# Three moves of loads around the end of the first projection of a quantised gated layer

### What is the reference?

```python
def bit_linear(x, w, b):
    gamma_x = jnp.clip(jnp.max(jnp.abs(x), axis=-1, keepdims=True), 1e-05, None)
    scale_x = 127.0 / gamma_x
    x_dq = jnp.clip(jnp.round(x * scale_x), -128.0, 127.0) / scale_x
    gamma_w = jnp.clip(jnp.mean(jnp.abs(w)), 1e-05, None)
    w_dq = jnp.clip(jnp.round(w / gamma_w), -1.0, 1.0) * gamma_w
    return jnp.einsum('bsd,hd->bsh', x_dq, w_dq) + b      # straight-through terms left out

x = layernorm(u + (butterfly(u @ W_b_rank @ W_b_state) @ W_c_rank @ W_c_model + D_vec * u))
gate = silu(bit_linear(x, gate_w, gate_b))                # 2048 -> 8192
val = bit_linear(x, val_w, val_b)                         # 2048 -> 8192
out = layernorm(x + bit_linear(gate * val, out_w, out_b)) # 8192 -> 2048
```

### What does the change do?

In the jobs, the fetch of a parked gate is issued right behind the store of h, ahead of the weight load and the output-weight load of the same turn. The raws of the first group get eight buffers: the four of before and four more in `oqb`, which the output weights have left by then. The eight first loads are issued by ScalarE three and two jobs before the last one, where four were issued in the last. To keep the second half of the first group off `oqb`, its home `A22` moves from buffer 6 to 7, and raw 16 waits for the last stores of h. Two of the four first loads of x for the residual (`load_x1`) move ahead of the last job, and the other two from product 1 to product 3. VectorE scales raws 1 to 7, where it scaled 1 to 5, before it computes the scales of tokens 512 to 2047, and has done 12, where it had done 10, before it takes these scales out of PSUM.

```diff
+N0 = 32
+def hs_slot(r):
+    return r % (2 * NHS) if r < N0 else r % NHS
+def hs_turn(r):
+    return sum(hs_slot(x) == hs_slot(r) for x in range(r + 1))
+def hs_last(r):
+    return max([x for x in range(r) if hs_slot(x) == hs_slot(r)], default=-1)
...
-HOME = [dict(A11=0, A12=1, S2=2, S1=3, A21=4, S3=4, S4=5, A22=6, F=7)]
+HOME = [dict(A11=0, A12=1, S2=2, S1=3, A21=4, S3=4, S4=5, A22=7, F=6)]
...
+    hs += [oqb[i // 2][:, i % 2 * 4:(i % 2 + 1) * 4, :]
+           .rearrange("p q d -> p (q d)").bitcast(F32)
+           .rearrange("p (k t) -> p k t", t=512) for i in range(NHS)]
...
             if j >= NA and JOBS[j - 1][0] == V_:
                 store_h(v_due)
                 v_due += 1
+            if j >= NA and JOBS[j][0] == G_ and JOBS[j][1] < 2 * NA:
+                load_sg(JOBS[j][1] - NA)
             if j + 7 < NJ:
                 load_w(j + 7)
...
-            if j >= NA and JOBS[j][0] == G_ and JOBS[j][1] < 2 * NA:
-                load_sg(JOBS[j][1] - NA)
             if j == NJ - 2:
...
                 load_ow(2)
+                e.wait_ge(v_wq, NJ)
+                load_x1(0)
+                load_x1(1)
...
-                    if g == 0 and p == 0 and c == 2:
+                    if g == 0 and p == 2 and c < 2:
                         e.wait_ge(v_shrow, 2)
-                    if g == 0 and p == 0 and c >= 2:
-                        load_x1(2 * c - 4)
-                        load_x1(2 * c - 3)
+                        load_x1(2 + c)
...
-        for step in FIRST[1:6]:
+        for step in FIRST[1:8]:
             make(step)
         e.wait_ge(p_mt, 2)
         scales(4, NT, pset[1])
-        for step in FIRST[6:10]:
+        for step in FIRST[8:12]:
             make(step)
...
             if r == 0:
                 e.wait_ge(p_job, NJ)
+            if r == N0 // 2:
+                e.wait_ge(st_h[0], 16 * (NH // 2))
+                e.wait_ge(st_h[1], 16 * (NH // 2))
...
-            if r >= 1 and r - 1 + NHS < len(RAWS):
+            if 1 <= r <= N0 - 2 * NHS:
+                load_hs(r - 1 + 2 * NHS)
+            if N0 - NHS < r <= len(RAWS) - NHS:
                 load_hs(r - 1 + NHS)
...
             elif j == NJ - 1:
-                e.wait_ge(v_wq, NJ)
-                for r in range(NHS):
-                    load_hs(r)
...
+            if j == NJ - 4:
+                e.wait_ge(v_wq, NJ - 2)
+                for r in range(NHS):
+                    load_hs(r)
+            if j == NJ - 3:
+                for r in range(NHS, 2 * NHS):
+                    load_hs(r)
```

More of the change, by code:

```diff
@@ L283, in build_program @@
     d_ow = sems("d_ow", NOW)
-    d_hs = sems("d_hs", NHS)
+    d_hs = sems("d_hs", 2 * NHS)
     d_x1 = sems("d_x1", NZ)
@@ L1023, in scale_h @@
             g, half, i = RAWS[r]
-            e.wait_ge(d_hs[r % NHS], slot_count(r, NHS))
-            e.tensor_tensor(hs[r % NHS].bitcast(I32), hs[r % NHS],
+            x = hs[hs_slot(r)]
+            e.wait_ge(d_hs[hs_slot(r)], 16 * hs_turn(r))
+            e.tensor_tensor(x.bitcast(I32), x,
                             shrow[:, g * 512:(g + 1) * 512].unsqueeze(1)
@@ L1108, in dve @@
         take_shrow(4, NT, pset[1])
-        for step in FIRST[10:26]:
+        for step in FIRST[12:26]:
             make(step)
@@ L1207, in load_hs @@
                     e.wait_ge(st_h[x], 16 * ((done + 1 - x) // 2))
-            if r >= NHS:
-                e.wait_ge(a_hq, r - NHS + 1)
-            e.dma_start(hs[r % NHS],
+            if hs_last(r) >= 0:
+                e.wait_ge(a_hq, hs_last(r) + 1)
+            if r in (NHS, NHS + 2):
+                e.wait_ge(st_oq[(r - NHS) // 2], 16 * (NH // 4))
+            e.dma_start(hs[hs_slot(r)],
                         h_scr[k:k + 2, :, g * 512:(g + 1) * 512]
                         .rearrange("k p t -> p k t")
-                        ).then_inc(d_hs[r % NHS], 16)
+                        ).then_inc(d_hs[hs_slot(r)], 16)
         def round_h(r):
@@ L1219, in round_h @@
                 e.wait_ge(p_job, NJ)
-            x = hs[r % NHS].bitcast(I32)
+            if r == N0 // 2:
+                e.wait_ge(st_h[0], 16 * (NH // 2))
+                e.wait_ge(st_h[1], 16 * (NH // 2))
+            x = hs[hs_slot(r)].bitcast(I32)
             for n in range(2):
```

### What did one profiled run look like?

The page is one execution under the profiler, slowest core; times in us unless marked ns, Lnnn a source line. Parts: engine busy times, 40 slices in busy tenths (PEclk is TensorE's granted clock), DMA queues, the critical chain, the costliest instruction groups (busy, mean ns, idle before and its releaser), DMA issues.

```text
span 3013.6 us, 32774 instructions; the slowest of 8 cores (2997.5 to 3013.6 us)
## 1 busy us (share of the span) xinstructions
PE 2825.6 (94%) x12748; PEld 1291.0 (43%) x12748; DVE 1472.3 (49%) x1178; ACT 1259.7 (42%) x1126; POOL 72.5 (2%) x20
## 2 busy tenths in 40 slices
PE   6778699999999999999999999999869989989998
PEld 2344344444444444444444444444324434434443
DVE  4555522222354444444587778888554433433311
ACT  3666665655444444444344443454223312222101
POOL 0222200000000000000000000000000000000000
PEclk7777699999999999999999999999989999999999
DMA  7999899998776777776698897996689898787754
GB/s 243 318 314 321 287 328 325 332 327 267 257 256 239 253 248 258 246 258 245 206 297 283 295 311 256 310 303 235 203 278 287 264 294 261 247 280 236 255 173 153
DMA packets 238664, 809.85 MB, mean 269 GB/s; under 512 B 14128, under 2 KB 129136, under 8 KB 166128
## 3 DMA queue, kind: packets, MB, share of 16 engines
q1 hardware_dynamic: 203696, 740.65, 74.3%
q10 hardware_dynamic: 34816, 67.12, 7.3%
HBM read 648.33 MB, written 159.38 MB: 268 GB/s over the span
## 4 chain that ended last, share of the span: by engine, by line
PE 74%; DMA 13%; DVE 5%; DVEq 2%; issue 2%; SPq 1%; ACT 1%; POOL 1%; ACTq 0%; POOLq 0%
PE pA L681 25%; PE pB L681 25%; PE pA L717 11%; PE pB L717 11%; DMA wst<-gw 4%; DMA park<-sg_scr 3%; DMA wst<-h_scr 2%; DMA os<-ow 2%; DMA os<-oq_scr 1%; DVEq L888 1%; DMA out<-zb 1%; PE pB L574 1%; POOL park L1307 1%; DVE oqb L875 1%; DVE oqb L884 1%
## 5 line engine op out<-in xcount | busy, mean ns | idle before, releaser
L681 PE MATMUL pB<-X,wq 128*128 128x512 bf16 x4096 | 896.5, 379 | 8.9 <-DVE sg L934 8.2
L681 PE MATMUL pA<-X,wq 128*128 128x512 bf16 x4096 | 895.8, 379 | 8.9 <-DVE sg L934 4.6
L681 PEld LDWEIGHTS pA<-X,wq 128*128 128x128 bf16 x4096 | 400.9, 98 | 493.6 <-issue 12.7
L681 PEld LDWEIGHTS pB<-X,wq 128*128 128x128 bf16 x4096 | 400.7, 98 | 493.8 <-issue 12.6
L1222 ACT ACTIVATE hq<-wst 128x512 f16<-128x512 int32 x256 | 145.9, 621 | 404.0 <-DVE wst L1025 400.8
L717 PE MATMUL pB<-os,hq 128*128 128x512 fp8e4 x1216 | 276.9, 388 | 31.7 <-ACT hq L1222 24.9
L1264 ACT ACTIVATE habs<-hb 128x2048 f32<-128x2048 f32 x63 | 120.2, 1907 | 393.2 <-DVE hmax L906 215.8
L717 PE MATMUL pA<-os,hq 128*128 128x512 fp8e4 x1184 | 264.6, 383 | 16.4 <-ACT hq L1222 11.1
L1185 ACT ACTIVATE wst<-wst,cols 128x2048 int32<-128x2048 f32 x128 | 254.2, 1987 | 3.6 <-DVEq L866 2.5
L1198 ACT ACTIVATE os<-os,cols 128x2048 int32<-128x2048 f32 x64 | 128.0, 2002 | 270.7 <-DMA os<-ow 270.7
L1025 DVE TENSOR_TENSOR wst<-wst,park 128x1024 int32<-128x1024 f32 x128 | 153.3, 1223 | 163.1 <-DMA wst<-h_scr 161.7
(11 more groups left out here) (138 smaller groups left out, 1844.1 us busy)
## 6 DMA issues: line engine op xcount, KB each, us to landing
os<-ow SPq DMA_DIRECT2D x128, 1024.0 KB, 10.6
wst<-gw SPq DMA_DIRECT2D x124, 1024.0 KB, 11.7
os<-oq_scr SPq DMA_DIRECT2D x75, 1024.0 KB, 7.6
wst<-vw SPq DMA_DIRECT2D x64, 1024.0 KB, 9.2
h_scr<-hb SPq DMA_DIRECT2D x64, 1024.0 KB, 10.7
wst<-h_scr ACTq DMA_DIRECT2D x128, 512.0 KB, 7.0
owb<-oq_scr SPq DMA_DIRECT2D x37, 1024.0 KB, 7.5
oqb<-vw SPq DMA_DIRECT2D x32, 1024.0 KB, 13.9
```

Source lines behind the costliest of these rows:

```text
L681: mm = e.matmul(ps[:, n * 512:(n + 1) * 512], wq[j % NWQ][:, k, :], X[:, k, n * 512:(n + 1) * 512], start=(k == 0), stop=(k == NK - 1))
```

### How long did it take before?

| | |
|---|---|
| median of 3 runs | 3028.03 us (3023.63 to 3029.57) |
| profiled execution | 3015.13 us, span of its slowest core 3013.6 us |
| spans of the 8 cores | 2997.5 to 3013.6 us |
| PE busy | 2825.6 us (94%) |
| DVE busy / ACT busy | 1472.3 us (49%) / 1259.7 us (42%) |
| DMA | 809.85 MB, mean 269 GB/s |

### What was expected?

The prediction took DMA transfers to bound the turn from the last job through the first two products, with a VectorE floor close by. It summed 3028 - 36 (turn) - 6 (parked gate) = 2986 us, range 2974 to 3004 us.

### Faster or slower?

Run time went down by 1.4%.

The changed kernel takes 2982.72 us, the median of its four runs; the ratio to the kernel before is 0.9862, with a 95% interval of 0.9840 to 0.9884. Of the 3028.03 us of the kernel before, that ratio takes away about 42 us (35 to 48 by the interval). The time is near the forecast of 2986 us. The profiled execution of after took 2984.41 us, that of before 3015.13 us, some 13 us under the median of before, so the two traces differ by less than the timed runs.

The account below looks back on a forecast made before the run.

Parts of the forecast that it names:

- The turn is lost time on the path, with DMA the resource to fill: Last job to end of product 2: 106.2 us against 55.3 needed, 51 us lost, DMA full in the middle.
- 22 MB at 300 to 328 GB/s make a turn of 70 us, a gain of 36: In the first two products: 22 MB left to move take 67 us at 328 GB/s, 73 at 300; put at 70.
- Moving the loads of x takes 4.2 MB out of the turn: In the first two products: all four loads of x (4.2 MB) leave, two earlier and two later.
- Later products keep their pace: After the first two products: no change of pace, so no term in the forecast time.
- a floor of 60 us: VectorE in the first two products: 31 scalings, six sums, token scales and evictions estimated at 60 us.
- The parked gate gives TensorE 5 to 8 us: In the jobs: an earlier gate fetch removes most waits for VectorE's evictions, giving 5 to 8 us; 6 in the sum.
- The strongest way to a loss: Turn and jobs: stalls stay, output weights delayed, weight loads cost jobs 10 us; about 3038 us, chance of slower 0.05.

### Why was the prediction right?

The direction and the size held: 2986 us was forecast, with 2974 to 3004 as the range, and 2982.72 us was measured. The main cause is that the turn, the stretch from the last job of the gate and value projections to the end of the first two products of the last projection, fell from 108.4 to 76.3 us on the mean of the cores. With up to eight loads of h (512 KB each) in flight instead of four and the loads of x (1 MB each) moved out, TensorE waited 8.0 us there for rounded h, where it had waited 36.2; it now waits 4.8 us for output weights. With four buffers for h in place of eight, and all else kept, the turn took 96.9 us and the whole kernel 3004 us.

That the sum came out so close is partly luck. It foretold 36 us for the turn and 6 for the parked gate, 42 in all; the stages gave 32.1 and 11.3 us and lost 4.4 in products 3 and 4, 39.0 in all. Errors of 3.9 too much, 5.3 too little and 4.4 left out nearly cancel.

- **The turn is lost time on the path, with DMA the resource to fill.** Right. Two products need 55.3 us at full clock and took 108.4. After the change DMA works at 0.97 and 305 GB/s through the turn, where it worked at 0.84 and 265. The granted clock in the turn rose from 0.84 to 0.93 as TensorE paused less, and its busy time fell by 8.8 us for the same matmuls.
- **22 MB at 300 to 328 GB/s make a turn of 70 us, a gain of 36.** The turn became 76.3 us, a gain of 32.1; 76.3 us at 305 GB/s are 23.2 MB, so the bytes were slightly too kind, and so was the rate of 314 GB/s that 22 MB in 70 us imply. The weaker step was to take the length from the bytes. DMA had been full in the middle 35 us only. With four buffers instead of eight, only 2.1 MB more belonged to the turn, worth 7 us, and it grew by 20.6 with DMA at 0.80. With four of the loads of h asked for late but all eight buffers kept (on another chip), the bytes of the turn were the same 2.1 MB more and it grew by 7.3 us, so the other 13.3 are the depth. With eight loads of output weights halved, 4.2 MB less in all, it shrank by 5.8, with DMA at 0.91. In these runs bytes set the turn only while enough loads were in flight and VectorE kept freeing buffers.
- **Moving the loads of x takes 4.2 MB out of the turn.** Right, and worth 15.0 us there (91.3 us with them put back). But two of them went to the third product.
- **Later products keep their pace.** This step failed. Products 3 and 4 took 60.2 us instead of 55.8, and 55.3 with the loads of x in their old place. With two of them moved there, TensorE waits 2.3 us for output weights and 1.1 us for a sum by VectorE, where it had no wait. So the move of the loads of x is worth 10.1 us by stages and not 15.0; the whole kernel showed about 5, within the noise of either.
- **VectorE's order.** I left it out of the sum except as a floor of 60 us. With VectorE scaling two loads of h fewer ahead of the scales of the later tokens, as in the kernel before, the turn was 5.9 us longer, so it belonged in the sum.
- **The parked gate gives TensorE 5 to 8 us.** Mis-sized: with the fetch put back the jobs took 12.7 us more (1786.3 against 1773.6), and the two traces give 11.3. I had added TensorE's waits for VectorE's evictions on one core, 10.6 us, and discounted them, without a row that called for it. All of them went: 8.8 us on the mean of the cores. What I left out is the lower granted clock behind one or two of the waits on each core, 2.1 us on the mean: behind a wait of 4.82 us the granted clock was 0.53 over 3.5 us, and 64 matmuls took 15.61 us instead of 13.98.
- **The strongest way to a loss.** It said that eight loads would only lengthen each other and delay the output weights, and that the gate's fetch would delay the weights of the jobs. Half of it came true, at a small price: the eight loads did lengthen each other (6.1 to 12.5 us and more) and did delay the output weights (7.9 to 17.4 us), but on core 4 this cost TensorE some 2 to 3 us a chunk where it had waited up to 8 us for h. The weight loads behind the parked gate were not late: from 700 to 2100 us TensorE waited for none, on any core.

The separate costs in the turn, 20.6 us for the four extra buffers, 15.0 for the loads of x and 5.9 for VectorE's order, add up to 41.5 and not to 32.1. Each was measured with the rest of the change in place, so they overlap; how was not measured. With the output weights halved TensorE still waits 4.61 us for rounded h on core 4, at a place where VectorE does sums and an eviction between two loads of h; whether this order is what bounds the turn next was not tried.

### What carries over to other kernels?

Where a buffer is refilled only after it was consumed, compute the cycle (landing, work, request) and divide it by the number of buffers before trusting bytes over bandwidth; here DMA sat at 0.80 on the very path that waited for it. Then follow what a deeper queue does to its neighbours: loads with few buffers, here three of output weights, met landing times twice as long. And when a stall of TensorE is priced, take its waits on the mean of the cores and add what the matmuls behind them lose at the lower clock. Busy time does not show that loss, as slow matmuls count as busy: it fell short by 10.6 us on one core, like the waits, where a count of matmuls gives 13.2.

### What did the runs show of the hardware?

The loads of h are issued by ScalarE and those of output weights by SyncE, yet with more of the former in flight the latter took longer, from 7.9 to 17.4 us to landing; with four buffers for h again it was 7.8. The Trainium skill, "DMA: Bandwidth & Descriptors", section "Issuing engines are not separate DMA queues", says that transfers run on the same 16 DMA engines and interleave whichever engine started them; the trace agrees.

With DMA at a share of 0.96 to 0.98, all cores at work, one core moved 301 to 308 GB/s in the turn, and 328 in the fullest 35 us of before. The Trainium skill, "HBM Reference", section "Specifications (TRN2)", gives an effective 358 GB/s a core; the measured rate lies 8 to 16% under that, and it is the measured one that sized the turn.
